# Two graph layers on one core: the means of the first layer norm by DMA, and a reordered fill

### Which function is being tuned?

```python
h = relu(layernorm(x))                          # over features, no gain
agg = (adj @ h) / max(sum(adj, -1), 1e-6)
x1 = x + relu(concat([h, agg]) @ Wab.T)
h2 = relu(layernorm(x1))
H, w = (adj != 0), adj[0, :]                    # incidence and hyperedge weights
A = diag(1 / (H @ w)) @ H @ diag(1 / H.sum(0)) @ H.T
g = relu(A @ (h2 @ W1.T) + b1)                  # 512 hidden features
g = layernorm(g) * gamma + beta
out = x1 + h2 + A @ (g @ W2.T) + b2
```

### Which lines change?

The means of graph b+4 are stored to DRAM (`store_means`, 256 values) at the end of a step and read back, broadcast to all partitions, in the next (`spread_means`). GpSimd subtracts them there (`centre_xT`), for `far` and no more for `ahead`; hT gets two buffers, x four, and its halves are made a round earlier. TensorE's transposes (`mean_row`) stay for graphs 0, 1 and 2 alone. The low half of B goes from ScalarE to VectorE (`B_low`). The loop's body is four steps. The fill of graphs 0 and 1 and of the weights is written out per engine, in a new order: Wab comes in two halves, its low half is shared by GpSimd and VectorE, and the sums of W2 use columns of gamma and beta, broadcast as weights.

```diff
 # sync
+            def store_means(g):
+                sp.wait_ge(mv1_ready, g.count(1))
+                sp.dma_start(mean_rows[g.slot].rearrange("(c p) -> p c", p=P), mv1[g.slot][:, :, 0],
+                             allow_slow_non_contiguous=True).then_inc(mean_stored[g.slot], 16)
+            def spread_means(g):
+                sp.wait_ge(mean_stored[g.slot], g.spread_count())
+                sp.dma_start(mean_bc[g.slot][:, :],
+                             mean_rows[g.slot].partition_broadcast(P)).then_inc(mean_spread[g.slot], 16)
 def step(b):
+                done, far, next_ = b.plus(-1), b.plus(3), b.plus(4)
+                load_x(next_); load_xT(far); load_adj(far); spread_means(far)
+                store_y(done); store_means(next_)
+            def fill():   # order of the loads
+                x0, xT0, WabT[0], WabT[1], adj0, x1, xT1, W2T, gamma, beta, x2, W1T, adj1, x3, b1, b2, xT2, adj2
+                store_means(g3)
 # gpsimd
+            def centre_xT(g):
+                pool.wait_ge(xT_loaded[g.slot], g.dma_count())
+                pool.wait_ge(mean_spread[g.slot], g.spread_count())
+                pool.wait_ge(hT_lo_ready, g.plus(-1).count(1))
+                pool.tensor_tensor(zT[:, :, :], xT_s[g.slot][:, :, :],
+                                   mean_bc[g.slot][:, :].unsqueeze(1).to_broadcast([P, NC, N]),
+                                   ALU.subtract).then_inc(zT_ready, 1)
 def step(b):
                 q_low(done); norm2(first); adj_low(ahead)
+                centre_xT(far)
                 rstd_1(far); rstd_3(b); w_low(ahead); y_part(first)
+            def fill():
+                constants(); rstd_1(g0); wab_low(); adj_low(g0); rstd_1(g1); gamma_mean()
+                B_low_first(); w_low(g0); w1_low(); rstd_1(g2); norm2(g0); adj_low(g1)
+                w2_centre(0); w2_centre(1); w_low(g1); w2_centre(2); w2_centre(3); y_part(g0); w2_low()
 # scalar, step(b)
-                B_lo <- HT * Be_lo      (first, after uT_hi)
-                hT_hi <- relu(zT)       (ahead, before relu of g)
+                hT_high(far)            # after Q_copy(ahead, 1), before squares_3(b)
+            def fill():
+                wab_high(0); wab_high(1); hT_high(g0); adj_high(g0); V_high(g0, 0); Q_copy(g0, 0)
+                B_high(g0); V_high(g0, 1); Q_copy(g0, 1); hT_high(g1); w1_high(); mean_copy()
+                adj_high(g1); A_high(g0, 0); A_high(g0, 1); V_high(g1, 0); Q_copy(g1, 0); w2_scale()
+                h_2(g0); h2_high(g0); V_high(g1, 1); Q_copy(g1, 1); cb_copy(); B_high(g1); hT_high(g2)
 # vector
+            def B_low(g):               # first, ahead of uT_low(b)
+                dve.wait_ge(Be_lo_ready, g.count(1))
+                for c in range(NC):
+                    i = dve.tensor_scalar(B_lo[:, c, 0:N], HT[:, c, :].bitcast(F32), Be_lo[:, c:c + 1], None, ALU.mult)
+                i.then_inc(B_lo_ready, 1)
 def step(b):
-                centre_xT()             (ahead)
-                relu_hT_low()           (ahead)
+                hT_low(far)             # last of the step
+            def fill():
+                stats_1(g0); aggr_1(g0); centre_xT(g0); wab_low(); hT_low(g0); stats_1(g1); aggr_1(g1)
...
 # tensor
 def step(b):
                 uT(b); R(first)
-                mean_row(ahead)
                 A(first, 0); hidden(b); A(first, 1); y_out(done); g_transposed(b); QV(ahead); q_raw(b)
+            def fill():
+                pe.wait_ge(const_ready, 1)
+                warm_up(28)
+                mean_row(g0)
+                warm_up(14)
+                pe.wait_ge(wab_ready, 2)
+                QV(g0); mean_row(g1); w2_sums(); R(g0); A(g0, 0); A(g0, 1); QV(g1); mean_row(g2); cb_sum()
```

More of the change, by code:

```diff
@@ L172, in gnn_two_layers_kernel, with run @@
          norm2_ready, x1b_ready, h2_lo_ready, q_lo_ready, ypart_ready) = (s[n] for n in names)
[L174 to L180, removed]
-                step(Graph(0, b, B))
[L182 to L186, removed]
+        LOOP_FROM, LOOP_ROUNDS = 1, (B - 5) // 4
+        def run(eng, step, fill):
+            for part in fill:
+                part()
+            with eng.Fori(0, LOOP_ROUNDS) as r:
+                for j in range(4):
+                    step(Graph(r, LOOP_FROM + j, B))
+            for b in range(LOOP_FROM + 4 * LOOP_ROUNDS, B + 1):
+                step(Graph(0, b, B))
+        g0, g1, g2, g3, g4 = (Graph(0, k, B) for k in range(5))
         block = ctx.enter_context(nc.Block())
@@ new lines, in fill @@
+            def fill():
+                load_x(g0)
+                load_xT(g0)
+                for k in range(NC):
+                    sp.dma_start(WabT_raw[:, k, :], WabT[k * P:(k + 1) * P, :]).then_inc(wab_loaded[k], 16)
+                load_adj(g0)
+                load_x(g1)
+                load_xT(g1)
+                sp.dma_start(W2T_raw[:, :, :], W2T.rearrange("(c p) o -> p c o", p=P)).then_inc(w2_loaded, 16)
+                sp.dma_start(gamma_s[:, :], gamma).then_inc(w2_loaded, 16)
+                sp.dma_start(beta_s[:, :], beta).then_inc(w2_loaded, 16)
+                load_x(g2)
@@ L202, in w1_w2 @@
                     sp.dma_start(b2_bc[:, c, :], b2.partition_broadcast(P)).then_inc(rows_loaded, 16)
[L204 to L219, removed]
+                load_xT(g2)
+                load_adj(g2)
+                store_means(g3)
+            run(sp, step, [fill, lambda: step(g0)])
             for k in (B - 2, B - 1):
@@ L252, in step @@
                 if done.exists:
[L253 to L256, removed]
+                    q_low(done)
                 if first.exists:
-                    pool.wait_ge(mv2_ready, first.count(1))
-                    pool.tensor_tensor(ve2[:, :], mv2[:, :, 1], eps_ln[:, :], ALU.add)
@@ L270, in step @@
-                if first.exists and not b.exists:
-                    w1_low()
-                if far.exists:
[L274 to L279, removed]
+                    norm2(first)
@@ L305, in _ @@
-            run(pool, step, {-3: constants, 0: w2_low})
+                    y_part(first)
+            def fill():
+                constants()
+                rstd_1(g0)
+                wab_low()
+                adj_low(g0)
+                rstd_1(g1)
+                gamma_mean()
+                B_low_first()
+                w_low(g0)
+                w1_low()
+                rstd_1(g2)
+                norm2(g0)
+                adj_low(g1)
+                pool.wait_ge(w2g_ready, 1)
+                pool.wait_ge(w2_mean_ready, 1)
+                pool.wait_ge(h2_lo_ready, 1)
+                w2_centre(0)
+                w2_centre(1)
+                w_low(g1)
+                w2_centre(2)
+                w2_centre(3)
+                pool.wait_ge(rows_loaded, 16 * (1 + NC))
+                y_part(g0)
+                w2_low()
@@ new lines, in cb_copy, with V_high, Q_copy @@
+            def cb_copy():
+                act.wait_ge(cb_summed, 1)
+                act.activation(cb_bc[:, :], ps_cb, ACT.Copy).then_inc(cb_ready, 1)
+            def V_high(g, c):
+                act.wait_ge(rstd1_ready, g.count(1))
+                act.wait_ge(QV_ready, g.count(NC, c + 1))
+                act.activation(V_hi[:, c, 0:F], ps_QV(g)[c][:, F:2 * F], ACT.Copy,
+                               scale=rstd1[g.slot][:, c:c + 1])
+            def Q_copy(g, c):
+                if isinstance(g.round, int) and g.off == 1:
+                    act.wait_ge(agg_ready, g0.count(1))
+                act.activation(Q1[:, c, :], ps_QV(g)[c][:, 0:F], ACT.Copy,
+                               scale=rstd1[g.slot][:, c:c + 1]).then_inc(QV_copied, 1)
@@ new lines, in B_high @@
+            def B_high(g):
+                act.wait_ge(Be_ready, g.count(1))
+                if g.plus(-1).exists:
+                    act.wait_ge(A_ready, g.plus(-1).count(NC))
+                act.activation(B_hi[:, :, N:N + 1], adjT_s[g.slot][:, :, 0:1], ACT.Copy)
+                for c in range(NC):
+                    i = act.activation(B_hi[:, c, 0:N], HT[:, c, :].bitcast(F32), ACT.Copy, scale=Be[:, c:c + 1])
+                i.then_inc(B_hi_ready, 1)
+            def step(b):
+                done, first, ahead, far = b.plus(-1), b.plus(1), b.plus(2), b.plus(3)
+                if b.exists:
+                    uT_high(b)
@@ L425, in _ @@
-            run(act, step, {-2: wab})
+                    squares_3(b)
+                if ahead.exists:
+                    B_high(ahead)
+            def fill():
+                wab_high(0)
+                wab_high(1)
+                hT_high(g0)
+                adj_high(g0)
+                V_high(g0, 0)
+                Q_copy(g0, 0)
+                B_high(g0)
+                V_high(g0, 1)
+                Q_copy(g0, 1)
+                hT_high(g1)
+                w1_high()
+                mean_copy()
+                adj_high(g1)
+                A_high(g0, 0)
+                A_high(g0, 1)
+                V_high(g1, 0)
```

(313 more changed lines are left out.)

596 lines of the change are left out of this document (297 added, 299 removed).

### Where does the old version spend its time?

One profiled execution on the slowest core, in us unless ns is written; L12 is line 12 of the kernel. 1 busy time (PEld: TensorE's weight loads), 2 busy tenths in 40 slices (PEclk: granted clock), 3 DMA queues, 4 the chain that ended last, 5 costly groups with the idle time before them and its releaser, 6 DMA issues.

```text
span 509.2 us, 11261 instructions
## 1 busy us (share of the span) xinstructions
PE 487.3 (96%) x3304; PEld 447.1 (88%) x3304; DVE 414.4 (81%) x1350; ACT 388.0 (76%) x972; POOL 274.3 (54%) x464
## 2 busy tenths in 40 slices
PE   3799999999999999999999999999999999999975
PEld 3578999999999999999999999999999999999974
DVE  3677899888889988888998888899888889988753
ACT  2578887777888777788877778887777888777753
POOL 2176545656655565665556566555656655565541
PEclk9999999999999999999999999999999999999999
DMA  8012222211222212122221112222211222210001
GB/s 271 28 53 64 83 84 82 62 63 40 82 82 82 82 62 60 43 82 82 82 82 62 62 41 82 82 82 82 62 60 43 82 82 82 82 62 21 23 22 42
DMA packets 36619, 35.80 MB, mean 70 GB/s; under 512 B 2432, under 2 KB 35968, under 8 KB 36608
## 3 DMA queue, kind: packets, MB, share of 16 engines
q1 hardware_dynamic: 36608, 35.66, 22.1%
HBM read 27.27 MB, written 8.39 MB: 70 GB/s over the span
## 4 chain that ended last, share of the span: by engine, by line
PE 92%; ACT 3%; DVE 2%; issue 1%; DMA 1%; POOL 0%; SPq 0%; POOLq 0%; DVEq 0%; ACTq 0%
PE bank L613 85%; PE bank L704 5%; PE bank L667 1%; DMA WabT_raw<-WabT 1%; ACT gT_hi L347 0%; ACT W2g L319 0%; ACT squares L412 0%; DVE zT L485 0%; ACT uT_hi L351 0%; ACT beta_bc L320 0%; ACT h L398 0%; ACT Wab_hi L311 0%; DVE x L525 0%; DVE h_lo L446 0%; ACT Q L338 0%
## 5 line engine op out<-in xcount | busy, mean ns | idle before, releaser
L613 PE MATMUL bank<-W_hi,gT_hi 128*128 128x256 f32 x256 | 72.4, 283 | 2.3 <-DVE A_lo L471 1.4
L446 DVE TENSOR_TENSOR uT_lo<-bank,uT_hi 128x512 fp32r<-128x512 f32 x32 | 22.1, 691 | 62.3 <-ACT uT_hi L351 62.3
L613 PE MATMUL bank<-W_hi,gT_lo 128*128 128x256 f32 x256 | 72.3, 282 | 0.0
L613 PE MATMUL bank<-W_lo,gT_hi 128*128 128x256 f32 x256 | 72.1, 282 | 0.0
L260 POOL TENSOR_TENSOR ve<-mv,eps_ln 128x2 f32<-128x2 f32 x32 | 6.2, 195 | 111.4 <-DVE mv L541 111.4
L613 PE MATMUL bank<-Wab_hi,hT_hi 128*128 128x512 f32 x128 | 53.8, 420 | 7.9 <-DVE hT_lo L477 7.9
L372 ACT ACTIVATE g<-g 128x512 f32<-128x512 f32 x64 | 40.5, 633 | 22.4 <-DVE g L464 21.6
L613 PE MATMUL bank<-W_hi,uT_hi 128*128 128x512 f32 x128 | 50.9, 398 | 1.4 <-DVE uT_lo L446 1.4
L613 PEld LDWEIGHTS bank<-W_hi,gT_hi 128*128 128x128 f32 x256 | 48.7, 190 | 3.9 <-DVE A_lo L471 1.6
L613 PE MATMUL bank<-Wab_hi,hT_lo 128*128 128x512 f32 x128 | 50.9, 398 | 0.0
L613 PE MATMUL bank<-W_hi,uT_lo 128*128 128x512 f32 x128 | 50.7, 396 | 0.0
(11 more groups left out here) (111 smaller groups left out, 1823.6 us busy)
## 6 DMA issues: line engine op xcount, KB each, us to landing
x_s<-x SPq DMA_DIRECT2D x32, 256.0 KB, 2.8
xT_s<-xT SPq DMA_DIRECT2D x32, 256.0 KB, 3.0
adjT_s<-adjT SPq DMA_DIRECT2D x32, 256.0 KB, 3.7
out<-y SPq DMA_DIRECT2D x32, 256.0 KB, 2.1
WabT_raw<-WabT SPq DMA_DIRECT2D x1, 512.0 KB, 5.5
W1T_raw<-W1T SPq DMA_DIRECT2D x1, 512.0 KB, 7.2
W2T_raw<-W2T SPq DMA_DIRECT2D x1, 512.0 KB, 8.2
b_bc<-b SPq DMA_DIRECT2D x1, 256.0 KB, 6.2
```

Of the source, the lines that this page charges most:

```text
L446: dve.tensor_tensor(out_, whole, hi.bitcast(F32), ALU.subtract).then_inc(lo_ready, 1)
L613: i = pe.matmul(out_[:, 0:rhs.shape[-1]], lhsT, rhs, start=n == 0, stop=n == len(pairs) - 1)
```

### How fast was the old version?

| | before |
|---|---|
| time, median of 3 runs | 511.96 us (511.34 to 512.03) |
| profiled execution: its time, its span | 510.99 us, 509.2 us |
| granted TensorE clock, mean | 0.997 |
| TensorE (PE) busy | 487.3 us (96%) |
| VectorE (DVE) busy | 414.4 us (81%) |
| ScalarE (ACT) busy | 388.0 us (76%) |
| GpSimd (POOL) busy | 274.3 us (54%) |
| TensorE idle before any group of matmuls, 170 to 462 us | 0.0 us |
| `mv1` transposes (L667), 170 to 462 us | 38, a pair each 14.9 us |

### What was expected?

The prediction took TensorE, busy 96% of the span, to set the time. From 511.96 us it took 6.4 us for the transposes and 5 us for the fill, giving 500.5 us, range 496.5 to 505 us.

### Did it help?

The edit cost 2.8% of the run time.

The changed kernel takes 525.78 us (median; 524.45 to 530.22) where the kernel before takes 512.0 us beside it: 1.0284 times as long, 95% interval 1.0231 to 1.0337. The forecast was 500.5 us, so 25 us lie between forecast and measurement.

What follows compares the result with a forecast made beforehand.

Steps and rivals of the forecast that it cites:

- two small DMAs should manage that: In the loop, means stored late in one round and wanted late in the next would return in time; no time given.
- The terms of the sum: Over the whole kernel, 6.4 us from the transposes and 5 us from the fill, taken off 511.96 us.
- Taking the transposes away: In TensorE's rounds, 29 pairs of transposes that spread the means go, 0.22 us each, 6.4 us in all.
- the fill: Before the loop, an earlier first product, a 2.17 us wait gone and W2's sums out of the way: 5 us.
- Its first product: In the fill, TensorE's first product would start near 9.5 us instead of 12.12, about 3.5 us gained.
- GpSimd's load: In each round, the subtraction adds about 1.3 us to GpSimd, fitting into 2.45 us of idle time.
- The other side: In every round, GpSimd's extra work or late means make TensorE wait half a microsecond: 515 us; slower had chance 0.05.

### Why was the prediction wrong?

**The main cause.** The means came back too late, because storing 256 single 4-byte values to DRAM took about 9 us, up to 11, and the broadcast behind it 3.4 to 6.3 us more. With the same bytes stored as 128 pieces of 8 the store took about 4 us, GpSimd no longer waited, and the whole change took 501.46 us, beside 512.63 for the kernel before, where the change as made took 525.78 beside 512.0. With the store left out, the time was 502.77 us. So the store's fineness alone turns a gain of 11 us into a loss of 14.

**The step that failed** is "two small DMAs should manage that": the prediction let GpSimd subtract the means a step after they were worked out, and gave their way through DRAM no price. The loop's DMAs on the page before move 256 KB each in 2 to 4 us, and the prediction took a store of 1 KB to be no dearer. Size was the wrong measure; how finely the bytes are cut was the better one. The Trainium skill, in "DMA: Bandwidth & Descriptors" (Specifications), puts line rate at transfers of 512 B or more, since below that a DMA engine reads, modifies and writes. Both stores measured here lie far below that, with pieces of 4 and of 8 bytes; no run tests the 512 B, or shows why a piece costs what it does.

**How a late DMA reached TensorE.** The subtraction on GpSimd started 1 to 2 us late in about every second step. Every engine takes its list in order, so whatever stood behind it came late as well. On ScalarE hT_hi, not needed until the next step, stood ahead of the squares and of B's high half; making hT's halves later, with the slow store left in, brought the time to 513.91 us, 11.9 us back. The other half is open: a part went through GpSimd's own list, the sums for the output and q_lo behind the subtraction, but TensorE's waits there are too short to account for it. In the profiled execution the steps grew from 14.82 to 15.56 us, 22 us in all. Its span is 28.8 us longer than that of the kernel with 128 pieces (528.4 and 499.6 us): TensorE waited 11.2 us for the last column of B_lo and once 3.0 us for q_lo, and its matmuls were busy for 13.1 us more (496.2 and 483.1 us), which was not taken apart.

**What the loads had to do with it.** The loads of x, xT and adjT stood behind the store in the same queue and landed late, x 11.4 us after its issue instead of 2.8. That alone cost nothing that counts: with the store kept, the broadcast left out and nobody waiting for the means, 502.62 us. Nor is the one queue the whole reason: with the store issued from ScalarE's queue, adjT, issued behind it from SyncE's, still took 7.9 us to land instead of 2.7. The kernel then took 512.17 us, and GpSimd hardly waited for the means any more, 0.5 us from 170 to 462 us.

**The terms of the sum were nearly right.** Taking the transposes away was forecast to save 29 x 0.22 = 6.4 us; with the means on time a step falls from 14.82 to 14.63 us, 30 x 0.19 = 5.7 us. For the fill 5 us were forecast; TensorE begins graph 1's uT at 40.58 us instead of 45.23, 4.6 us. Its first product was put near 9.5 us and came at 10.37. The 500.5 us are within 1 us of what the change takes with a quicker store.

**GpSimd's load** did fit, as forecast: 1.29 us a step, as read from a GpSimd instruction of the same shape, and with the store left out TensorE waits for the last column of B_lo only once, 1.8 us.

**The other side** that the prediction named, the means' way through DRAM coming late in every round, is close to what happened; it was priced at 515 us, half a microsecond a round, and a slower kernel was given a chance of 0.05. The lateness cost 24.3 us, about 0.84 us over each of 29 rounds. The way through DRAM should have been priced before the sum, since nothing read from the trace before bore on it.

### What carries over to other kernels?

Count the pieces of a DMA, not its bytes: a [128, 2] corner of a tile that goes out element by element can take longer than a full 256 KB tile, and laying the values side by side can be the whole difference. Before a result takes a way round through DRAM, add up store, issue and load against the time to its use; and put the work that waits for it behind everything on its engines that TensorE needs sooner. When a chain names one DMA, look whether the waits of the engine name another that landed later.

### What did the runs show of the hardware?

One store of 1 KB a step was slow enough to raise the load queue's share of the DMA engines' time: 26.7% with the store left out, 30.2% with 128 pieces a step, 39.5% with 256. Issued from another queue, it still held up a load: adjT landed 7.9 us after its issue instead of 2.7.

In the changed kernel TensorE once waited 3.04 us for q_lo (at 98.34 us). The table by windows (stretch; length; TensorE's busy time and instructions; granted clock; DMA share; GB/s) shows the clock after that:

```profile
94.00:98.00 4.00, 1.30 (x8) 1.00 0.60 128
98.00:100.00 2.00, 1.66 (x11) 0.85 0.35 66
100.00:102.00 2.00, 2.00 (x11) 0.50 0.00 0
102.00:104.00 2.00, 2.00 (x9) 0.80 0.02 4
104.00:108.00 4.00, 4.00 (x31) 1.00 0.24 70
```

The engine took up its work at 98.34 us, was granted 0.85 on average to 100 us and 0.50, that is 1.2 GHz, from 100 to 102 us, and was back at 2.4 GHz by 104: a fall that came after the wait, with the engine already at work again. The residual on VectorE took 0.68 us in the kernel before and 1.20 us with the store left out, for the same operation at the same shape; what it shares with GpSimd at that moment was not tried.
